# Grouped convolution and LoRA FFN on one core: single-pass filler products, W transposed in one pass and added in PSUM, later context biases moved

## What was changed

- Filler products become fp32r products of 512 columns (the identity, rounded to fp32r by VectorE into `ident_r`, read four times over), written to bank 3 of `ps_conv`. There are ten of them (before: eight fp32 products of 128 columns), also at two new places.
- The load of the LoRA weights is issued ahead of that of the channel bias.
- In the head only group 0's context bias is computed and added; those of groups 1 to 3 are computed by TensorE behind the first channel's products and added by VectorE behind the last `wt_lo`.
- W is transposed by `transpose` into `ps_conv`; ScalarE copies it to `wnat_t` (which is `w_nat`, no longer needed), TensorE makes the LoRA product in `ps_y`, and VectorE adds both into `ps_conv`. Then the split into `wt_hi` and `wt_lo` follows as before.

```diff
# scalar
-            act.dma_start(lw_nat[:], ...)      # was last
+            act.dma_start(lw_nat[:], ...)      # now ahead of chan_nat
             for lt in range(KT):
-                act.wait_ge(weff_ps, lt + 1)
+                act.wait_ge(wnat_ps, lt + 1)
+                nc.scalar.copy(wnat_t[:, lt, :], ps_conv[:, lt, :]).then_inc(wnat_ready, 1)
+            for lt in range(KT):
+                act.wait_ge(weff_ready, lt + 1)
                 nc.scalar.copy(wt_hi[:, lt, :], ps_conv[:, lt, :]).then_inc(wt_hi_ready, 1)
                 if lt == KT - 2:
                     c_hi(0, 0)
# vector
             dve.wait_ge(ident_ready, 1)
+            nc.vector.tensor_copy(ident_r[:], ident[:]).then_inc(ident_r_ready, 1)
...
-            nc.vector.tensor_tensor(conv_bias[:], ps_y[:, 3, :].rearrange("p (g n) -> p g n", g=GROUPS),
-                                    chan_rows[:].unsqueeze(2).to_broadcast([P, GROUPS, N]), ALU.add
+            nc.vector.tensor_tensor(conv_bias[:, 0, :], ps_y[:, 3, 0:P], chan_rows[:, 0:1].to_broadcast([P, N]), ALU.add
                                     ).then_inc(bias_ready, 1)
...
             conv_evict(0, 0)
             conv_evict(0, 1)
             for lt in range(KT):
+                dve.wait_ge(wnat_ready, lt + 1)
+                dve.wait_ge(lora_ps, lt + 1)
+                nc.vector.tensor_tensor(ps_conv[:, lt, :], wnat_t[:, lt, :], ps_y[:, lt, :], ALU.add
+                                        ).then_inc(weff_ready, 1)
+            for lt in range(KT):
                 dve.wait_ge(wt_hi_ready, lt + 1)
                 nc.vector.tensor_tensor(wt_lo[:, lt, :], ps_conv[:, lt, :], wt_hi[:, lt, :].bitcast(F32), ALU.subtract
                                         ).then_inc(wt_lo_ready, 1)
+            dve.wait_ge(bias_ps, 2)
+            nc.vector.tensor_tensor(conv_bias[:, 1:GROUPS, :], ps_y[:, 3, P:M].rearrange("p (g n) -> p g n", n=N),
+                                    chan_rows[:, 1:GROUPS].unsqueeze(2).to_broadcast([P, GROUPS - 1, N]), ALU.add
+                                    ).then_inc(bias_ready, 1)
+            dve.wait_ge(bias_ready, 2)
# tensor
             def keep_busy(times):
                 for _ in range(times):
-                    nc.tensor.matmul(ps_conv[:, 0, 0:P], ident[:], ident[:], start=True, stop=True)
+                    nc.tensor.matmul(ps_conv[:, 3, :], ident_r[:], ident_r[:].unsqueeze(1).to_broadcast([P, KT, P]),
+                                     start=True, stop=True)
+
+            def context_bias(g):
+                return nc.tensor.matmul(ps_y[:, 3, g * P:(g + 1) * P], ctxw_t[:, g, :], cond_t[:], start=True, stop=True)
 
             pe.wait_ge(ident_ready, 1)
-            keep_busy(WARM_UP)
+            pe.wait_ge(ident_r_ready, 1)
+            keep_busy(2)
             pe.wait_ge(taps_in, LANDED)
...
             nc.tensor.transpose(ps_y[:, 2, 0:P], cond_nat[:], ident[:]).then_inc(cond_ps, 1)
+            keep_busy(1)
...
             keep_busy(2)
+            pe.wait_ge(cond_t_ready, 2)
+            context_bias(0).then_inc(bias_ps, 1)
             pe.wait_ge(chan_wide_ready, 1)
             nc.tensor.matmul(ps_y[:, 0, C:C + GROUPS], chan_wide[:], ident[0:GROUPS, 0:GROUPS], start=True, stop=True
                              ).then_inc(chan_ps, 1)
-            pe.wait_ge(cond_t_ready, 2)
-            for g in range(GROUPS):
-                mm = nc.tensor.matmul(ps_y[:, 3, g * P:(g + 1) * P], ctxw_t[:, g, :], cond_t[:],
-                                      start=True, stop=True)
-            mm.then_inc(bias_ps, 1)
+            keep_busy(2)
             pe.wait_ge(lw_spread_ready, 1)
...
-            keep_busy(3)
+            keep_busy(2)
...
+            for t in range(MT):
+                pe.wait_ge(w_perm_act if t % 2 else w_perm_pool, KT * (t // 2 + 1))
+                for lt in range(KT):
+                    if t == 0:
+                        pe.wait_ge(conv_ready, lt + 1)
+                    mm = nc.tensor.transpose(ps_conv[:, lt, t * P:(t + 1) * P], w_perm[:, t, lt * P:(lt + 1) * P], ident[:])
+                    if t == MT - 1:
+                        mm.then_inc(wnat_ps, 1)
             pe.wait_ge(a_perm_ready, KT)
             pe.wait_ge(bt_ready, 1)
             for lt in range(KT):
-                pe.wait_ge(conv_ready, lt + 1)
-                nc.tensor.matmul(ps_conv[:, lt, :], a_perm[:, lt * P:(lt + 1) * P], bt[:], start=True, stop=True)
-            pe.wait_ge(w_perm_act, KT * MT // 2)
-            pe.wait_ge(w_perm_pool, KT * MT // 2)
-            for lt in range(KT):
-                for t in range(MT):
-                    mm = nc.tensor.matmul(ps_conv[:, lt, t * P:(t + 1) * P], w_perm[:, t, lt * P:(lt + 1) * P], ident[:],
-                                          start=False, stop=True, skip_group_check=True)
-                mm.then_inc(weff_ps, 1)
-            pe.wait_ge(conv_ready, HALVES * QUADS)
+                pe.wait_ge(conv_ready, QUADS + lt + 1)
+                nc.tensor.matmul(ps_y[:, lt, :], a_perm[:, lt * P:(lt + 1) * P], bt[:], start=True, stop=True
+                                 ).then_inc(lora_ps, 1)
             for g in range(GROUPS - 1):
                 for o in range(CG):
+                    if g == 0 and o == QUADS - 1:
+                        pe.wait_ge(bias_ready, 2)
                     ffn(g, o)
+                    if g == 0 and o == 0:
+                        for later in range(1, GROUPS):
+                            mm = context_bias(later)
+                        mm.then_inc(bias_ps, 1)
```

More of the change, by code:

```diff
@@ L49, in adaln_ffn @@
     SPLIT_COL = WIN * CHUNKS[1][1] - PAD
-    WARM_UP = 2
     LANDED = 16
@@ L65, in adaln_ffn @@
         ident = sb("ident", [P, P])
+        ident_r = sb("ident_r", [P, P], F32R)
         xp = sb("xp", [P, C, LP])
@@ L78, in adaln_ffn @@
         a_perm = sb("a_perm", [P, L])
+        wnat_t = w_nat
         b_nat = sb("b_nat", [P, SQ // RANK, M // SQ, RANK])
@@ L118, in adaln_ffn @@
         ident_ready = sem("ident_ready")
+        ident_r_ready = sem("ident_r_ready")
         diag_zero = sem("diag_zero")
@@ L142, in adaln_ffn @@
         w_perm_pool = sem("w_perm_pool")
-        weff_ps = sem("weff_ps")
+        wnat_ps = sem("wnat_ps")
+        wnat_ready = sem("wnat_ready")
+        lora_ps = sem("lora_ps")
+        weff_ready = sem("weff_ready")
         wt_hi_ready = sem("wt_hi_ready")
@@ L274, in _ @@
             act.dma_start(ctxw_nat[:], ctx_w).then_inc(ctxw_in, LANDED)
+            act.dma_start(lw_nat[:], lora_weights.rearrange("(i a) -> i a", a=1)).then_inc(lw_in, LANDED)
             act.dma_start(chan_nat[:], chan_bias.rearrange("(g o) -> g o", o=CG)).then_inc(chan_in, LANDED)
-            act.dma_start(lw_nat[:], lora_weights.rearrange("(i a) -> i a", a=1)).then_inc(lw_in, LANDED)
             def load_x(g):
```

## The program it belongs to

```python
# x (128, 32, 512), cond (128, 128); all fp32
conv = conv1d(x, weight, groups=4, taps=9, pad=4)          # weight (32, 8, 9)
conv = conv + (cond @ c_weight.T)[:, :, None] + chan_bias[None, :, None]
h = einsum('bsd,nrd->nbsr', conv, lora_A)                   # 8 adapters of rank 16
lora = einsum('nbsr,nor->bso', h, lora_B * (2.0 * lora_weights)[:, None, None])
out = x + (conv @ W.T + ffn_bias) + lora                    # W (512, 512)
```

## The kernel as it stood

| what | before |
|---|---|
| median of 3 runs | 140.13 us (140.03 to 141.3) |
| profiled execution, its own time | 140.54 us |
| profiled span | 138.8 us |
| TensorE busy | 134.3 us, 97% of the span |
| VectorE / ScalarE / GpSimd busy | 67.1 / 29.1 / 81.6 us |
| chain that ended last: TensorE's share | 97% |
| ScalarE cast of a channel or of a quarter of the weight, 128x512 | mean 622 ns (L285), 586 ns (L312) |
| ScalarE cast of the first channel (L285) | starts at 26.58 us |
| first product of the first channel (L453) | starts at 27.30 us, after 0.35 us idle |

### One profiled run, no edit

The page is one execution under the profiler, slowest core; times in us unless marked ns, Lnnn a source line. Parts: engine busy times, 40 slices in busy tenths (PEclk is TensorE's granted clock), DMA queues, the critical chain, the costliest instruction groups (busy, mean ns, idle before and its releaser), DMA issues.

```text
span 138.8 us, 2989 instructions
## 1 busy us (share of the span) xinstructions
PE 134.3 (97%) x1259; PEld 98.5 (71%) x1259; DVE 67.1 (48%) x97; ACT 29.1 (21%) x55; POOL 81.6 (59%) x63
## 2 busy tenths in 40 slices
PE   5999999999999999999999999999999999999992
PEld 4895555888567488886584688874855888888891
DVE  3389384647873281199351732693814423113231
ACT  2512900883000006033000027200000094000000
POOL 2000930199999999949997019978980089900000
PEclk9999999999999999999999999999999999999999
DMA  4999937889996558999226758621078388033043
GB/s 52 333 313 317 368 115 177 207 198 329 286 380 191 148 194 199 344 306 397 113 66 156 241 136 232 239 112 46 0 200 252 86 207 319 6 145 151 5 194 109
DMA packets 17334, 27.30 MB, mean 197 GB/s; under 512 B 1672, under 2 KB 6440, under 8 KB 17320
## 3 DMA queue, kind: packets, MB, share of 16 engines
q1 hardware_dynamic: 15024, 22.82, 54.6%
q10 hardware_dynamic: 2296, 4.28, 9.8%
HBM read 10.31 MB, written 8.39 MB: 135 GB/s over the span
## 4 chain that ended last, share of the span: by engine, by line
PE 97%; issue 1%; POOL 0%; DVE 0%; POOLq 0%
PE ps_y L453 64%; PE ps_conv L441 18%; PE ps_conv L466 3%; PE ps_conv L512 3%; PE ps_conv L517 3%; PE ps_y L441 2%; PE ps_y L491 1%; PE ps_y L479 1%; PE ps_y L487 0%; PE ps_conv L496 0%; DVE xp L426 0%; PE ps_y L473 0%; POOL ident L231 0%; PE ps_conv L484 0%; POOL ident L229 0%
## 5 line engine op out<-in xcount | busy, mean ns | idle before, releaser
L250 POOL TENSOR_TENSOR ct_lo<-ct,ct_hi 128x512 fp32r<-128x512 f32 x32 | 40.4, 1296 | 26.1 <-ACT ct_hi L285 26.1
L376 DVE TENSOR_TENSOR xp<-ps_y,xp 128x512 f32<-128x512 f32 x31 | 21.2, 684 | 40.8 <-PE ps_y L453 38.8
L245 POOL TENSOR_TENSOR xp<-xp,ffn_bias_rows 128x1024 f32<-128x1024 f32 x16 | 37.9, 2396 | 1.3 <-DVE xt L355 1.3
L453 PE MATMUL ps_y<-wt_hi,ct_hi 128*128 128x512 f32 (+1 forms) x132 | 35.3, 389 | 0.3 <-issue 0.3
L453 PE MATMUL ps_y<-wt_lo,ct_hi 128*128 128x512 f32 (+1 forms) x132 | 34.5, 383 | 0.0
L453 PE MATMUL ps_y<-wt_hi,ct_lo 128*128 128x512 f32 (+1 forms) x132 | 34.4, 383 | 0.0
L285 ACT CAST ct_hi<-ct 128x512 fp32r<-128x512 f32 x32 | 19.4, 622 | 69.8 <-DMA ct<-conv 69.0
L453 PEld LDWEIGHTS ps_y<-wt_hi,ct_hi 128*128 128x128 f32 x132 | 23.9, 188 | 10.0 <-issue 5.5
L453 PEld LDWEIGHTS ps_y<-wt_lo,ct_hi 128*128 128x128 f32 x132 | 24.4, 188 | 4.9
L453 PEld LDWEIGHTS ps_y<-wt_hi,ct_lo 128*128 128x128 f32 x132 | 24.4, 188 | 4.9
L441 PE MATMUL ps_conv<-xt,toep 32*32 32x512 f32 x672 | 25.6, 641 | 0.0
(11 more groups left out here) (46 smaller groups left out, 34.7 us busy)
## 6 DMA issues: line engine op xcount, KB each, us to landing
ct<-conv SPq DMA_DIRECT2D x64, 128.0 KB, 2.5
out_dram<-xp SPq DMA_DIRECT2D x15, 512.0 KB, 3.3
xp<-in_x_dram ACTq DMA_DIRECT2D x2, 2048.0 KB, 12.4
xp<-in_x_dram SPq DMA_DIRECT2D x2, 1040.0 KB, 8.8
xp<-in_x_dram SPq DMA_DIRECT2D x2, 1008.0 KB, 7.3
w_nat<-in_L_ffn_W_dram SPq DMA_DIRECT2D x4, 256.0 KB, 7.4
b_nat<-in_L_ffn_lora_B_dram SPq DMA_DIRECT2D x4, 64.0 KB, 6.7
a_nat<-in_L_ffn_lora_A_dram SPq DMA_DIRECT2D x1, 256.0 KB, 6.9
```

The costliest lines, as they stand in the source:

```text
L245: nc.gpsimd.tensor_tensor(part, part, ffn_bias_rows[:].unsqueeze(1).to_broadcast([P, 2, M]), ALU.add).then_inc(xres_ready, 1)
L250: nc.gpsimd.tensor_tensor(ct_lo[:, o, :], ct[:, o, :], ct_hi[:, o, :].bitcast(F32), ALU.subtract).then_inc(lo_ready, 1)
L376: nc.vector.tensor_tensor(row, ps_y[:, n % QUADS, :], row, ALU.add).then_inc(y_ready, 1)
L453: mm = nc.tensor.matmul(ps_y[:, bank, cols], c[:, n % CG, lt * P:(lt + 1) * P], w[:, lt, cols], start=(lt == 0 and c is ct_hi and w is wt_hi),
```

## Expected

TensorE was taken to bound the kernel nearly everywhere (97% of the chain of waits). Gain 1.4 to 2.5 us at the convolutions, plus 0.1, less 0.7: 0.8 to 1.9, taken as 1.2, so 138.9 us, range 137.6 to 140.2.

## Timing with the edit

New time over old: 1.0112, so slower.

The changed kernel takes 141.88 us, median of 12 runs (141.77 to 142.1), beside 140.19 us for the kernel before (12 runs, 139.69 to 141.3) in the same job: ratio 1.0112, 95% interval 1.0089 to 1.0135. It is slower, by 1.1%. 138.9 us with a range of 137.6 to 140.2 was forecast.

The account below looks back on a forecast made before the run.

Parts of the forecast that it names:

- The head: Before group 0's first convolution: with three quarters of the context bias gone, it starts at about 10.0 us, 1.4 us earlier.
- The clock: Group 0's first convolution: if longer fillers bring the high clock before it, about 1.1 us more goes.
- The weight path: Making the weight: transposes fall from 3.7 to perhaps 1.9 us; 1.8 us saved on TensorE becomes waiting, 0.1 us left.
- The moved biases: Behind the first channel: six passes of context bias at the high clock, about 0.12 us each, add 0.7 us.
- The named way to a slower time: Fillers take back the bias's time; TensorE, idle ahead of the first channel, drops its clock; with added bias about 141.5 us.

## Afterwards

### Why the prediction was wrong

The forecast was a gain of 1.2 us (0.8 to 1.9); the kernel lost 1.7 us by the medians and 1.4 us between the two profiled executions. The forecast was added up from 1.4 us or more at the head, 0.1 at the weight and -0.7 for the moved biases. Up to the second channel the traces show nothing at the head, -1.1 in a pause that the sum did not have, 0.5 at the weight and -0.6 for the biases. So two steps failed: the earlier start of the convolution, and the instruction supply, which was put at nothing.

**Main cause: TensorE ran out of instructions in the second half of group 0's convolution.** A 16 KB instruction load began at 17.24 us in place of 15.25, and TensorE stood without a weight load for 1.17 us, until 19.75. That is 1.09 us at the end of the convolution, on the chain of waits that ended last. In six executions with such a pause (0.37 to 2.0 us) the next weight load came 2.4 to 2.6 us after the instruction load began; in the four without, TensorE came to that place 2.9 to 3.7 us after it. The pause always stood ahead of weight load 222 of the program, also in the kernel before when it had one; ten semaphore-only instructions put ahead moved it by exactly five weight loads. With TensorE's program untouched but a 1040 KB load of x held back, the instruction load began at 14.96 us and the pause was gone. With four fillers fewer the instruction load began at 15.71 us, the pause shrank to 0.37 us, and the kernel took 140.28 us, 1.6 us less than the changed one. These 1.6 us are most of the pause and an earlier start together; a run that takes away the pause and nothing else was not had, since both kernels with the x load moved lost the time again by late data.

Why the load begins 2 us later in the changed kernel stays open. The changed kernel has 43 weight loads ahead of the convolution, the kernel before 55, and both start the convolution at 11.43 us, so that any given count is reached later in the changed one. The traces fit a request that is made while the first half runs and that goes behind the x load's packets when it comes a little later: without that x load it began at 14.8 to 15.0 us in three executions, with it either at 15.3 to 15.7 or at 17.05 to 17.9. That order in the queue is argued, not shown. A guess built on it (that ten instructions ahead would bring the request forward) failed: the load began at 17.33 us.

The late load may also be why the changed kernel hardly varies (141.77 to 142.1 us) while the kernel before varies by 1.6 us; with one profiled execution of each, that is not shown. In the run with ten instructions ahead the convolution was 0.6 us ahead at the higher clock level and still got its next instructions only at 19.90 us. What the early rise of the clock gave there, the late instructions took away.

**The head: a start at 10.0 us was forecast, 11.43 was measured.** This step failed. Three quarters of the context bias did leave (2.01 us before, 0.56 after, from start to start). But the ten wide fillers take 5.9 us against 4.6 us for the eight before, and the first starts at 1.98 in place of 1.53 us, as it waits for the rounded identity: 1.3 and 0.45 us, which use up the 1.45 and the 0.3 us that the other small products take less. The forecast's sum had no term for the new fillers. With four taken out, the convolution started at 9.89 us, bound by the turned x.

**The clock: a rise ahead of the convolution was held possible; it did not come.** The page's clock row reads full in the head, before and after, but the products tell of the lower level: the median product of the first half took 1052 ns, as before, and 587 ns in the second half. Nor did the earlier start help, since the first half then ran at the lower level from 9.89 to 14.98 us. The moment varies between executions in which TensorE runs the same program: with the x load moved, the kernel before ran the whole first half at 587 ns a product, from 11.64 us on; without that edit products of that length begin at about 14.8 us. The Trainium skill, "TensorE: Matmul & The Clock Gate", What's actually happening, says that the moment of the rise varies with where the first product falls; the traces here agree as far as the moment varies between executions, here by more than a microsecond.

**The weight path: the mechanism was right, the gain was larger.** That TensorE's saving would turn into waiting for ScalarE and VectorE, with 0.1 us left, was forecast. Counted from the end of the convolution, `wt_lo` at 9.2 us and the end of the high x low products at 9.4, against 9.5 before, were forecast; measured were 8.6 for `wt_lo` and 9.0 (20.8 to 29.8) against 9.5 (19.7 to 29.2) for the products. TensorE's passes over W fell from 3.73 to 1.97 us, and 1.14 us of waiting for the first channel's cast and 0.5 us for `wt_lo` stood in their place. With the weight made as before, the changed kernel took 0.35 us more, 142.23 us.

**The moved biases: 0.7 us forecast, 0.59 measured** (30.69 to 31.28 us), with another 0.1 us at the start of the next products. That term was right, but the gain that it was to buy at the head did not come: with the context biases of groups 1 to 3 back in the head the kernel took 140.77 us, 1.1 us less than the changed one. In its profiled execution, one of the three longest of ten (141.8 us), a pause of 1.02 us stood at the same load; what the others did was not seen.

**The named way to a slower time** (the fillers take back what the bias frees, and the clock falls in the wait ahead of the first channel, together 141.5 us) had its first half right. Its other half, a fall of the clock in the 1.1 us wait, did not happen: the products behind it took 1.1 us for four, as before. Its 141.5 us lie near the 141.88 by luck: the 1.09 us of missing instructions stood in place of the slower clock.

### What to carry to other kernels

A row of TensorE or its weight loads that stops and names only "issue" in the midst of equal instructions may be waiting for the program itself: look for the small "instruction" packets among the DMA queues, and at what bulk loads were issued just ahead of them. Short instructions in close order are where such a delay shows; here 96 weight loads with their products go in 3.7 us, a pair every 39 ns. Count a filler at what it takes on its engine, beside what it is to replace, and take it out once to see whether the clock rises any later.

### What the runs showed of the hardware

- The first instruction load of 16 KB took 1.0 to 1.15 us in ten executions, and where TensorE was waiting it went on 2.4 to 2.6 us after the load began, in six executions.
- A wait of 1.14 us on TensorE cost no clock (granted 1.00 from 26.0 to 32.0 us); one of 2.97 us was followed by a granted clock of 0.51 from 29.0 to 32.5 us, the lower level, with four products in 1.9 in place of 1.1 us. The fall set in while TensorE was at work again, 1.0 us after the wait ended.
- A semaphore-only instruction is not free: 24 of them at the start of TensorE's program (48 waits in the source, packed in pairs) put its first product off from 1.98 to 3.71 us, ten from 1.98 to 2.19.
- The first half of the same convolution took 2.8 us (start to start) at the higher level and 5.1 us at the lower.
